# First layer of a four-layer transformer on one core: masked values built by GpSimd in three buffers, a new order of the work on VectorE, and the second half of each block's scores copied by ScalarE and subtracted by GpSimd

## The edit

- `value_blocks` moves from VectorE to GpSimd; ScalarE copies the values out of the bank for it, and the masked values have three buffers instead of two.
- In the second half (q = 1) ScalarE copies the scores from the banks to SBUF, VectorE takes the maxima from SBUF (`maxima`), and GpSimd subtracts them in place; ScalarE then applies the exponential. The first half stays as it was.
- A token's own importance comes from TensorE transposes at the start (`own`) and not from a VectorE operation in each `keep`.
- VectorE's order in an iteration is new: `heads_normed(t - 2)` and `keep(t + 2)` come earlier.
- The one-hots are half as wide (64), the list of row numbers in two halves, with eight buffers; `list_rows` has more operations, and TensorE twice as many small multiplications.
- GpSimd normalizes three of each eight row tiles at the start, and the transposes of the expert scores move into iteration 0.

```diff
-        eq4 = carve(256, CT)
+        eq8 = carve(256 * CT).bitcast(BF16).rearrange("p (j a c) -> p j a c", a=2, c=CT)
         lo16 = carve(128).bitcast(BF16).rearrange("p (i b e) -> p i b e", b=B, e=E0)
-        lists16 = carve(128 * CT * 2).bitcast(BF16).rearrange("p (j k w) -> p j k w", k=CT, w=2)
-        lists_rhs = lists16.rearrange("p (i b e) k w -> p i b e (k w)", b=B, e=E0)
+        lists16 = carve(256 * CT * 2).bitcast(BF16).rearrange("p (j a k w) -> p j a k w", a=2, k=CT, w=2)
...
-        oh = [fresh[:, n * E0 * 64:(n + 1) * E0 * 64].bitcast(BF16).rearrange("p (e s) -> p e s", s=128) for n in range(OH_EACH)]
+        oh = [fresh[:, n * E0 * 32:(n + 1) * E0 * 32].bitcast(BF16).rearrange("p (e s) -> p e s", s=64) for n in range(OH_BUFS)]
...
-        vblk = [in_l2(4, 128) for _ in range(2)]
...
+        vblk = [in_l2(4, 128) for _ in range(3)]
...
+                pool.wait_ge(g_pow, c + 1)
+                for t in range(8 * c + 5, 8 * c + 8):
+                    last = pool.tensor_scalar(xn_all[:, t, :], x_sb[:, t, :], mv_all[:, t, 0:1], rstd_all[:, t:t + 1], ALU.subtract, ALU.mult)
+                last.then_inc(g_xnp, 1)
...
+            def value_blocks(c):
+                pool.wait_ge(a_va, c + 1)
+                need(pool, a_o, c - 2)
+                pool.tensor_tensor(vblk[c % 3][0:KEEP], vals[c % 2][0:KEEP].unsqueeze(1).to_broadcast([KEEP, 4, 128]),
+                                   C["vsel"][0:KEEP, :].rearrange("p (j d) -> p j d", d=128), ALU.mult).then_inc(a_vbe, 1)
+
+            def shifted(c):
+                w = P0[c % 2][1]
+                pool.wait_ge(a_mx, c + 1)
+                pool.tensor_tensor(w, w, spread(mx0[1].unsqueeze(2), H0, KEEP), ALU.subtract).then_inc(a_sub1, 1)
+
             def biased(c):
                 tt = slice(2 * c, 2 * c + 2)
                 pool.tensor_tensor(x_sb[:, tt, :], x_sb[:, tt, :], spread(bo_eff.unsqueeze(1), 2, D), ALU.add).then_inc(a_bias, 1)
 
             pool.wait_ge(w_in["const"], 16)
             key_blocks(0)
+            value_blocks(0)
             pool.wait_ge(g_bv, 3)
             pool.wait_ge(g_xn, TILES // 4)
             for t in range(B):
+                shifted(t)
                 if t + 1 < B:
                     key_blocks(t + 1)
+                    value_blocks(t + 1)
                 biased(t)
...
                 act.wait_ge(a_B, c + 1)
                 need(act, a_kb, c - 1)
                 act.activation(kselT[c % 2], PS[7][:, 128:128 + KEEP], ACT.Identity, bias=L["bk"]).then_inc(a_kse, 1)
+                need(act, a_vbe, c - 1)
+                act.activation(vals[c % 2][0:KEEP], PS[7][0:KEEP, 0:128], ACT.Copy).then_inc(a_va, 1)
+
+            def scores_out(c):
+                act.wait_ge(a_s, 2 * c + 2)
+                need(act, a_pt, 8 * (c - 1))
+                act.activation(P0[c % 2][1].rearrange("p (g h) k -> p g h k", h=GROUP), SCORES, ACT.Copy).then_inc(a_cp, 1)
 
             def exps(c, q):
                 w = P0[c % 2][q]
-                act.wait_ge(a_sub, 2 * c + q + 1)
+                act.wait_ge(a_sub1 if q else a_sub, c + 1)
...
             for t in range(B):
                 if t + 1 < B:
                     queries_kept_out(t + 1)
                 if t:
                     turned_out(t - 1, range(0, 4))
+                scores_out(t)
                 if t:
                     turned_out(t - 1, range(4, 8))
                 if t + 1 < B:
...
-                for t in range(8 * c, 8 * c + 8):
+                for t in range(8 * c, 8 * c + 5):
                     last = dve.tensor_scalar(xn_all[:, t, :], x_sb[:, t, :], mv_all[:, t, 0:1], rstd_all[:, t:t + 1], ALU.subtract, ALU.mult)
                     if t % 4 == 3:
                         last.then_inc(g_xn, 1)
+                last.then_inc(g_xn, 1)
...
-                own = impc[:, p, n:n + 1]
-                link(dve.scalar_tensor_tensor(junk[:, 0:128], row[:, n * 128:(n + 1) * 128], 1.0, ident, ALU.mult, ALU.mult, accum_out=own))
+                own = own_all[:, 2 * c + n:2 * c + n + 1]
...
-            def shifted(c, q):
-                dve.wait_ge(a_s, 2 * c + q + 1)
+            def maxima(c):
+                dve.wait_ge(a_cp, c + 1)
+                need(dve, a_sub1, c)
+                dve.tensor_reduce(mx0[1], P0[c % 2][1], AX, ALU.max).then_inc(a_mx, 1)
+
+            def shifted(c):
+                q = 0
+                dve.wait_ge(a_s, 2 * c + 1)
                 need(dve, a_pt, 8 * (c - 1))
                 link(dve.tensor_reduce(mx0[q].rearrange("p (g h) -> p g h", h=GROUP), SCORES, AX, ALU.max))
                 dve.tensor_tensor(P0[c % 2][q].rearrange("p (g h) k -> p g h k", h=GROUP), SCORES,
...
             def onehots(m):
                 for n in range(OH_EACH * m, OH_EACH * (m + 1)):
...
                     i, b = n % 2, n // 2
-                    need(dve, b_ohu, n - OH_EACH + 1)
-                    dve.tensor_tensor(oh[n % OH_EACH], spread(lo16[:, i, b, :].unsqueeze(2), E0, 128), spread(iota16.unsqueeze(1), E0, 128),
+                    need(dve, b_ohu, n - OH_BUFS + 1)
+                    dve.tensor_tensor(oh[n % OH_BUFS], spread(lo16[:, i, b, :].unsqueeze(2), E0, 64), spread(iota16[:, 0:64].unsqueeze(1), E0, 64),
                                       ALU.is_equal).then_inc(b_oh, 1)
-
-            def value_blocks(c):
-                dve.wait_ge(a_kse, c + 1)
-                dve.wait_ge(a_B, c + 1)
-                need(dve, a_o, c - 1)
-                dve.tensor_tensor(vblk[c % 2][0:KEEP], PS[7][0:KEEP, 0:128].unsqueeze(1).to_broadcast([KEEP, 4, 128]),
-                                  C["vsel"][0:KEEP, :].rearrange("p (j d) -> p j d", d=128), ALU.mult).then_inc(a_vbe, 1)
 
             def count(r):
                 bits = C["bits"][:, 3 * r:3 * r + 3]
...
-                link(dve.tensor_scalar(hi, pos, 128.0, None, ALU.is_ge))
-                for c in range(2, CT):
-                    link(dve.scalar_tensor_tensor(hi, pos, 128.0 * c, hi, ALU.is_ge, ALU.add))
-                link(dve.scalar_tensor_tensor(lo16.rearrange("p i b e -> p (i b e)"), hi, -128.0, pos, ALU.mult, ALU.add))
-                link(dve.tensor_tensor(eq4, spread(hi.unsqueeze(2), 256, CT), spread(C["iota"][:, 0:CT].unsqueeze(1), 256, CT), ALU.is_equal))
-                link(dve.tensor_tensor(lists16[:, :, :, 0], eq4, spread(C["tileno"].unsqueeze(2), 256, CT), ALU.mult))
-                link(dve.tensor_scalar(lists16[:, :, :, 1], eq4, C["pidx"], None, ALU.mult))
+                link(dve.tensor_scalar(hi, pos, 64.0, None, ALU.is_ge))
+                for c in range(2, 2 * CT):
+                    link(dve.scalar_tensor_tensor(hi, pos, 64.0 * c, hi, ALU.is_ge, ALU.add))
+                link(dve.scalar_tensor_tensor(lo16.rearrange("p i b e -> p (i b e)"), hi, -64.0, pos, ALU.mult, ALU.add))
+                for a in range(2):
+                    link(dve.tensor_tensor(eq8[:, :, a, :], spread(hi.unsqueeze(2), 256, CT),
+                                           spread(C["iota"][:, 0:2 * CT].rearrange("p (c a) -> p a c", a=2)[:, a, :].unsqueeze(1), 256, CT), ALU.is_equal))
+                    link(dve.tensor_tensor(lists16[:, :, a, :, 0], eq8[:, :, a, :], spread(C["tileno"].unsqueeze(2), 256, CT), ALU.mult))
+                    link(dve.tensor_scalar(lists16[:, :, a, :, 1], eq8[:, :, a, :], C["pidx"], None, ALU.mult))
...
-            keep(0, 0)
-            keep(0, 1)
+            dve.wait_ge(g_own, 1)
+            link(dve.tensor_copy(own_all[:, 0:8], PS[7][:, 0:8]))
+            for n in range(4):
...
-            keep(1, 1)
-            value_blocks(0)
-            dve.wait_ge(g_bv, 2)
-            dve.tensor_tensor(bo_eff, PS[6][:, 256:384], L["bo"], ALU.add).then_inc(g_bv, 1)
-            dve.wait_ge(g_sct, 1)
-            dve.tensor_copy(scT_f, PS[6][:, 0:256]).then_inc(g_sm, 1)
-            dve.wait_ge(g_sm, 9)
+            dve.wait_ge(g_ownc, 2)
 
             for t in range(B):
-                shifted(t, 0)
+                shifted(t)
+                if t == 0:
+                    dve.wait_ge(g_bv, 2)
+                    dve.tensor_tensor(bo_eff, PS[6][:, 256:384], L["bo"], ALU.add).then_inc(g_bv, 1)
+                    dve.wait_ge(g_sct, 1)
+                    link(dve.tensor_copy(scT_f, PS[6][:, 0:256]))
+                if t >= 2:
+                    heads_normed(t - 2)
                 if 0 <= 2 * t - 1 < ROUNDS:
                     decide(2 * t - 1)
                 if 2 * t < ROUNDS:
...
                     list_index()
                 if OH_FROM <= t < OH_FROM + 4:
                     onehots(2 * (t - OH_FROM))
-                if t >= 2:
-                    heads_normed(t - 2)
-                shifted(t, 1)
+                maxima(t)
                 if t >= 2:
                     added(t - 2)
-                if t + 1 < B:
-                    value_blocks(t + 1)
+                if t + 2 < B:
+                    keep(t + 2, 0)
+                    keep(t + 2, 1)
```

(90 more changed lines are left out.)

## What the kernel has to compute

```python
# attention: 16 heads of 8; each sequence keeps the 76 keys of highest importance
h = relu(x @ wi1.T + bi1);  importance = (h @ wi2.T + bi2)[..., 0]
_, top_idx = top_k(importance, 76)
scores = einsum('bhqd,bhkd->bhqk', Q, K) / sqrt(8)   # others than the kept keys: -inf
out = softmax(scores) @ V;  out = out @ wo.T + bo
# ffn: 8 experts, each takes its 512 best of the 4096 tokens
scores = softmax(xt @ wg);  top_scores, sel = top_k(scores.T, 512)
routed = xt[sel] * top_scores
out = zeros.at[sel].add((silu(routed @ w1) * (routed @ w3)) @ w2)
```

## Where the time went without the edit

| | |
|---|---|
| median of three runs | 2398.11 us |
| the profiled execution's own time | 2397.89 us |
| its span in the profile | 2396.1 us |
| busy share of the span, PE, DVE, ACT, POOL | 87%, 62%, 47%, 36% |
| attention loop, from the first maxima of t = 0 to those of t = 15 | 47.45 to 382.83 us |
| busy us in 160.00 to 181.30 (one iteration), PE, DVE, ACT, POOL | 14.12, 15.59, 7.64, 1.29 |
| granted TensorE clock in it | 0.84 |
| busy us in 280.00 to 309.45 (one with one-hots), PE, DVE, ACT, POOL | 18.06, 21.87, 7.77, 1.29 |
| granted TensorE clock in it | 0.73 |
| VectorE, four one-hots of 128x1024 bf16, twice an iteration | 4.62 us |
| VectorE, `list_rows` (t = 9), from its copy of the positions to its last operation | 246.65 to 252.40 us |

### Profiler output for the unedited kernel

How to read it: one execution, slowest core, us unless ns; L and a number is a source line. 1 busy time by engine, 2 the same in 40 slices (tenths; PEclk the granted TensorE clock), 3 DMA queues, 4 the chain that set the end, 5 groups by cost and what they waited for, 6 DMA issues and landing times.

```text
span 2396.1 us, 47726 instructions
## 1 busy us (share of the span) xinstructions
PE 2093.6 (87%) x15920; PEld 1566.4 (65%) x15936; DVE 1485.0 (62%) x4338; ACT 1123.8 (47%) x3584; POOL 854.9 (36%) x1386
## 2 busy tenths in 40 slices
PE   4666666719999999999999999999997999999998
PEld 2444444416777777777777766666665777777776
DVE  6777775316656666656666654555555777777776
ACT  3333223214545444445445445545554556555654
POOL 1000005454544444444444431111113445444444
PEclk8888778959999999999999989999998999999999
DMA  4000001550000000000000000000000000000001
GB/s 151 1 1 1 1 1 36 150 124 8 2 1 2 1 2 1 2 1 2 1 2 2 2 1 0 0 0 0 0 0 1 2 2 2 2 2 2 2 2 36
DMA packets 32070, 32.67 MB, mean 14 GB/s; under 512 B 5489, under 2 KB 30193, under 8 KB 31089
## 3 DMA queue, kind: packets, MB, share of 16 engines
q1 hardware_dynamic: 26224, 25.63, 3.2%
q0 software_dynamic: 5632, 4.33, 1.4%
HBM read 21.43 MB, written 8.52 MB: 12 GB/s over the span
## 4 chain that ended last, share of the span: by engine, by line
PE 67%; issue 17%; DVE 6%; ACT 4%; POOL 3%; DMA 2%; POOLq 1%; DVEq 0%; SPq 0%; ACTq 0%
PE bank L1197 8%; PE bank L1186 6%; PE bank L1123 5%; PE bank L1172 4%; PE bank L1169 4%; PE bank L1219 4%; PE bank L1166 3%; PE bank L1108 2%; PE bank L1110 2%; PE bank L1109 2%; PE bank L1189 2%; PE bank L1585 2%; PE bank L1607 2%; PE bank L1609 2%; PE bank L1608 2%
## 5 line engine op out<-in xcount | busy, mean ns | idle before, releaser
L1481 POOL TENSOR_TENSOR work<-work 128x128 f32<-128x128 f32 (+1 forms) x1048 | 503.3, 511 | 731.9 <-DVE work L1379 731.9
L1259 ACT ACTIVATE work<-bank,work 128x128 f32<-128x128 f32 x524 | 191.8, 366 | 622.2 <-DVE work L1368 622.2
L1374 DVE COPY work<-bank 128x384 f32<-128x384 f32 x520 | 281.9, 547 | 31.5 <-PE bank L1197 3.6
L1260 ACT ACTIVATE work<-bank,work 128x256 f32<-128x256 f32 x524 | 247.1, 472 | 0.0
L1197 PE MATMUL bank<-w_const,work 128*128 128x128 f32 x1560 | 228.1, 282 | 0.4 <-POOL work L1481 0.4
L1367 DVE TENSOR_REDUCE work<-bank 128x1 f32<-128x128 f32 x524 | 149.4, 285 | 109.3 <-PE bank L1172 102.7
L1368 DVE TENSOR_REDUCE work<-bank 128x1 f32<-128x256 f32 x524 | 216.4, 413 | 0.1
L1197 PEld LDWEIGHTS bank<-w_const,work 128*128 128x128 f32 x1560 | 166.1, 141 | 45.8 <-issue 39.2
L1400 DVE COPY work<-bank 128x512 f32<-128x512 f32 x136 | 94.0, 691 | 163.9 <-PE bank L1118 156.9
L1186 PE MATMUL bank<-work 128*64 128x256 f32 x1032 | 168.3, 404 | 0.6 <-DVE work L1400 0.6
L1278 ACT ACTIVATE work<-bank 128x512 f32<-128x512 f32 x266 | 162.4, 610 | 6.4 <-PE bank L1110 6.4
(11 more groups left out here) (326 smaller groups left out, 5015.9 us busy)
## 6 DMA issues: line engine op xcount, KB each, us to landing
w_l<-in_l SPq DMA_DIRECT2D x1, 3210.5 KB, 10.7
w_l<-in_l SPq DMA_DIRECT2D x1, 3080.0 KB, 17.8
w_f<-in_f SPq DMA_DIRECT2D x1, 3072.0 KB, 14.0
x_sb<-in_x SPq DMA_DIRECT2D x4, 512.0 KB, 5.9
normed_rows<-work SPq DMA_DIRECT2D x1, 2048.0 KB, 9.3
residual<-x_sb SPq DMA_DIRECT2D x1, 2048.0 KB, 9.4
qk<-in_qk SPq DMA_DIRECT2D x2, 1024.0 KB, 15.4
x_sb<-residual SPq DMA_DIRECT2D x4, 512.0 KB, 6.1
```

What stands on the lines that cost most here:

```text
L1260: act.activation(pr[g % 4][:, Q1], scored(i, g)[:, Q1], ACT.Exp, bias=nmx[:, g % 4, 1:2], accum_out=sm[:, g % 4, 1:2]).then_inc(s_ex.s, 1)
L1374: dve.tensor_copy(pt[g % 4], PS[2 + g % 2][:, 0:384]).then_inc(s_te.s, 1)
L1481: ins = pool.tensor_tensor(w, w, spread(rc[:, g % 4, q:q + 1], w.shape[1]), ALU.mult)
```

## Forecast, written ahead of the run

TensorE was taken to become the limit, at 16.5 us an iteration. The terms 38 + 39 + 3 + 2 - 14 = 68 us gave 2330 us, taken as 2335 us for unseen handshakes, range 2311 to 2366 us.

## Timing with the edit

The kernel now needs 2.7% less time.

With the change the kernel takes 2333.26 us (median of four runs, 2332.06 to 2337.98), before it 2398.51 us in the same comparison: a ratio of 0.9732, with a 95% interval from 0.9715 to 0.9749, or 65.3 us less. The span of the profiled execution goes from 2396.1 to 2330.3 us. Nearly all of it comes from the first layer: VectorE begins the first of the experts' work at 423.62 us before and at 358.68 us after, 64.9 us earlier.

What follows compares the result with a forecast made beforehand.

Steps and rivals of the forecast that it cites:

- The main cause: First layer's loop: waits, not a busy engine, set the period; VectorE waits 4.40 us for the previous block's heads before masking.
- the ring: First layer's loop: VectorE waits for heads, TensorE then for VectorE; masking on GpSimd with three buffers was to open this.
- TensorE, busy 14.1 us, becomes the limit: First layer's loop after the change: TensorE sets an estimated 16.5 us an iteration, 4.8 us less; VectorE's load about 13 us.
- The strongest way to slower: GpSimd's subtraction beside VectorE takes several times its estimate, four engines close an equally long ring: 2412 us; slower 0.03.
- eight iterations with counts (t = 1 to 8): First layer's loop: 4.8 us less in each of eight iterations, 38 us.
- iterations with one-hots (t = 10 to 13): VectorE saves half of 9.2 us, TensorE's multiplications return about 2: near 19.5 us, 4 x 9.7 = 39 us less.
- start: The start, before the loop's iterations, gives 3 us.
- iteration 9, with the lists: Iteration 9 gives about 2 us, because its longer lists eat what it gains.
- later gather: End of the phase: GpSimd must first subtract in block 15, so the gather issues later and 14 us come back.

## Review

### Why the prediction was right in its sum, and where a step of it was wrong

The forecast was 2335 us, in a range of 2311 to 2366, and the kernel takes 2333.26 us where it took 2398.51.

**The main cause, a wait taken off VectorE's queue, held.** The forecast said that before the change nobody was full: VectorE waited 4.40 us in each iteration for the previous block's heads (the products of the weights with the masked values) before it could mask the values, and TensorE then for VectorE. With the masking alone put back on VectorE, behind its wait and with two buffers, the changed kernel takes 2375.6 us: 42.4 of the 65.3 us are gone, and both waits are back, 4.35 us on VectorE and 5.17 us on TensorE. It was the waiting and not the 0.7 us of work. The forecast named the move and the third buffer together as what opens the ring. With the masking on GpSimd and two buffers the kernel takes 2339.4 us: the move alone is worth 36.2 us, the third buffer 6 us more, near the spread of the runs. Whether three buffers with the masking left on VectorE would have done as well was not run. Of the other 23 us, 8.3 go with the half-wide one-hots and their lists, which cost that much when they alone are put back to the full width; what the new order on VectorE, the copy of the scores by ScalarE and the ready-made own importance gave was not separated.

**The step that failed: "TensorE, busy 14.1 us, becomes the limit" at 16.5 us, with VectorE's load at about 13 us.** VectorE stayed the limit: it is busy 15.1 of the 16.9 us that an iteration of t = 1 to 8 takes in the mean. The forecast counted what VectorE no longer has to do and took the work on GpSimd for free. It isn't: VectorE's operations with two inputs in SBUF, and its `tensor_scalar` without accumulator, stand still until the running GpSimd operation ends. Three operations of `keep`, by which VectorE chooses the kept keys of a later sequence, meet GpSimd's subtraction, key blocks and masking. Over the 28 calls of `keep` in the loop, the listing by line of the changed kernel gives (columns: busy us, mean ns, idle before):

```profile
L464 DVE SCALAR_TENSOR_TENSOR w_l<-work,w_const 128x256 f32<-128x256 f32 x28 | 33.3, 1188 | 1.0
...
L467 DVE TENSOR_SCALAR w_l<-w_const,w_l 128x76 f32<-128x76 f32 x28 | 19.2, 684 | 1.0
...
L466 DVE TENSOR_TENSOR w_l<-w_l 128x1 f32<-128x1 f32 x28 | 10.2, 365 | 1.0
```

and the same with the masking on VectorE, where GpSimd's operations miss the `keep`:

```profile
L456 DVE SCALAR_TENSOR_TENSOR w_l<-work,w_const 128x256 f32<-128x256 f32 x28 | 13.6, 484 | 1.0
...
L459 DVE TENSOR_SCALAR w_l<-w_const,w_l 128x76 f32<-128x76 f32 x28 | 7.3, 259 | 1.0
...
L458 DVE TENSOR_TENSOR w_l<-w_l 128x1 f32<-128x1 f32 x28 | 4.8, 170 | 1.0
```

That is 62.7 against 25.7 us for the same work: 37 us of VectorE standing still, 2.6 in each of 14 iterations. Without them VectorE's load in t = 1 to 8 would be 12.4 us (an estimate: 15.1 less 2.6), so the forecast's 13 us were near for the work and left out the hold. With GpSimd's subtraction cut from 2.22 us to one head's 0.31 us, and nothing changed on VectorE or TensorE, the kernel takes 2310.2 us, 23.1 less, and t = 1 to 8 go from 134.9 to 120.0 us. In t = 8, where TensorE's granted clock was 1.00 in both, the iteration goes from 16.68 to 15.34 us, just the 1.34 us by which one operation of `keep` is shorter. The page SBUF — State Buffer of the Trainium skill, section "Who interferes with whom", has this rule: VectorE and GpSimd share one port pair, a VectorE instruction with two SBUF inputs (beside a GpSimd instruction that reads SBUF) or in a two-port mode contends for it, whoever issues first keeps it for the whole instruction, and `tensor_reduce` and the `tensor_scalar` that writes its accumulator stay out of it. The trace agrees with the hold, 1.82 for 0.48 us and 1.24 for 0.26 us, and with the comparison that writes its accumulator, 0.47 us beside GpSimd and alone. On `tensor_reduce` no run here bears it out: the maxima from SBUF never ran beside a GpSimd operation.

**The strongest way to slower** was sought in the right place, but on the wrong engine. The forecast had GpSimd's subtraction take several times its estimate beside VectorE. It took 2.22 us each time, inside the estimate of 2.0 to 2.6; VectorE paid.

**The terms of the sum.** The forecast's terms against the stages of the two traces:

| term | forecast us | measured us |
|---|---|---|
| eight iterations with counts (t = 1 to 8) | -38 | -32.5 |
| iterations with one-hots (t = 10 to 13) | -39 | -45.7 |
| start | -3 | -3.4, but iteration 0 takes 1.6 more |
| iteration 9, with the lists | -2 | +3.9 |
| iteration 14 | 0 | -0.3 |
| later gather | +14 | +11.7 |
| sum | -68 | -64.8 |

The sum is near because misses cancel, and that is luck. The iterations with counts missed by the hold on VectorE. Those with one-hots were forecast at 19.5 us for a TensorE that pays for twice as many small multiplications; they take 17.6, and with the wide one-hots put back alone 21.8, of which VectorE is busy 21.2: VectorE sets them. (The forecast's own term is 4 x 9.7 us, while 29.4 less 19.5 is 9.9; before, the four took 29.0 us in the mean.) In iteration 9 the forecast had the longer lists eat most of the gain and leave 2 us; they cost more than the gain. `list_rows`, which writes them, takes 14.3 us where it took 5.75: at the old durations the added operations would be 5.2 us (an estimate from their rows), but one product of the halved lists takes 2.43 us and not 1.36, the other 1.37 and not 0.82. What else the change saves in this iteration, nearly 5 us, did not cover 8.6 us.

**The late gather held**, in mechanism and size. GpSimd issues it 9.5 us behind the last block's first maxima, before the change 2.2 us ahead of them. With the last block's subtraction alone put back on VectorE the gather starts 10.2 us earlier and the kernel takes 2324.8 us, 8.5 less.

**Moving the subtraction to GpSimd brought nothing that shows.** With it back on VectorE in all blocks the kernel takes 2330.7 us (2329.2 to 2334.0), where the changed one takes 2333.3 (2332.1 to 2338.0). Sixteen subtractions of 1.42 us come back to VectorE and TensorE waits 11.3 us over the loop for what stands behind them; against that, VectorE stands still 22.5 us less and the gather is issued 11.3 us earlier beside the last block's maxima. In that kernel TensorE's granted clock was also 0.71 in t = 10 to 13, where it was 0.86 in the changed one, and the stage took 7.6 us more with VectorE's busy time only 0.6 us longer. What the move costs at the same clock is therefore open; it may be more than the times say.

### What to carry to other kernels

In a queue that runs in order, look for the instruction that waits for another engine ahead of work that doesn't need what it waits for; moving it, 0.7 us of work, together with a third buffer gave 42 of 65 us here, and the buffer only 6 of these. Before work goes from VectorE to GpSimd, list the VectorE operations that will run beside it: those with two SBUF inputs get longer by what is left of the GpSimd operation, so 1.42 us saved can cost as much again (here 22.5 us of standing still for 22.7 us of work moved). And an engine that has a next duty, here the gather that ends the phase, should not be given the last iteration's share of moved work.

### What the runs showed of the hardware

An operation on a single column is held up like a big one: VectorE's 128x1 sum takes 0.16 us alone, 0.53 us beside the end of GpSimd's key blocks and, in the kernel with two buffers and the masking on GpSimd, 1.17 us beside the masking. GpSimd may be held as well, which no run here tells apart: its key blocks take 0.69 us with VectorE idle beside them and 0.88 us where VectorE's held `keep` operation had come free just before. GpSimd's subtraction of 128x1216 in f32 takes 2.22 us, VectorE's 1.42 to 1.43.

TensorE's granted clock in t = 1 to 8 was 0.83 before, 0.85 with the change and 0.93 with the shortened subtraction, where the gaps on TensorE are the smallest (99.6 us busy of 120.0). It doesn't follow the waits alone: with the masking back on VectorE it was 0.81 in this stage, with TensorE busy 111.6 of 155.2 us, and with the subtraction back on VectorE 0.71 in t = 10 to 13, with TensorE busy 71.1 of 78.0. A transposition of the weights takes 0.42 us a piece in the changed kernel where TensorE had just waited 2.64 us, and 0.27 us later in the same iteration. So a wait taken away can also pay in the work behind it; how much of the 65 us is the clock's was not separated.
